# Two attention layers: batch statistics taken during layer 1, normalisation folded into the weights, last sums merged with the next batch's projections

### What does this kernel compute?

```python
# layer 0
xn = group_norm(x, gamma, beta)                  # 32 groups of 4 channels, over all 4096 positions
q, k, v = wq @ xn + bq, wk @ xn + bk, wv @ xn + bv       # 128 x 4096 each
weights = softmax(q.T @ k / sqrt(128), axis=-1)  # 4096 x 4096
x = x + wo @ (v @ weights.T) + bo
# layer 1
theta, phi, g = theta_w @ x + theta_b, phi_w @ x + phi_b, g_w @ x + g_b   # 64 x 4096 each
attention = softmax(theta.T @ phi, axis=-1)      # 4096 x 4096
out = x + W_w @ (g @ attention) + W_b
```

### What does the change do?

- During layer 1, each step brings one chunk of 512 columns of the next batch's input into the stage buffer `xs`, and VectorE takes its statistics (`B0`); the buffer is shared with the chunks that `g` is projected from.
- The input is no longer normalised. The gain is folded into copies of the three weight matrices (`wke`, `wqe`, `wve`), and the mean, by three products with those, into the biases of keys and query, and into a value bias `vbe` that reaches theta, phi, g and the output by further products. GpSimd's addition over the residual is gone.
- The last group's sums and the next batch's statistics, projections and first scores become one function, `turn`, with a list of its own for each engine. The output's projection uses the sums' banks (`pair`) instead of the score slots; keys, query and scores use the slots, all but one value projection too.
- Stores and loads of the residual go by quarters. After the last batch only the sums, output projections and stores are run. The orders inside layer 1 change in some places. The functions of layer 0's groups keep their orders.

```diff
-PE_ORDER = ('SSPPSPSP', 'TPSSPPSSP', 'PSSPPSSP', 'PGSSPSSPP')
+PE_ORDER = ('SSPPSPSP', 'TPSSPPSPS', 'PSSPSPPS', 'GPSSPSPSP')
-ACT_ORDER = ('E0 H6 E1 E2 H7 E3'.split(),
-             'T0 H6 E0 E1 E2 E3 H7'.split(),
-             'E0 E1 H6 E2 E3'.split(),
+ACT_ORDER = ('E0 H6 E1 E2 E3'.split(),
+             'T0 H3 H6 E0 H7 E1 E2 E3'.split(),
+             'H6 E0 E1 E2 E3'.split(),
              'H3 E0 E1 D0 E2 E3 D1 H6 H7'.split())
 DVE_ORDER = ('M0 M1 M2 M3'.split(),
-             'A0 T0 M0 M1 M2 M3'.split(),
-             'M0 M1 A1 M2 M3'.split(),
-             'A2 G0 M0 M1 D0 M2 M3 R0 D1 W0 A3 R1 W1'.split())
+             'A0 T0 M0 M1 M2 M3 B0'.split(),
+             'M0 M1 M2 A1 M3'.split(),
+             'G0 A2 M0 M1 M2 D0 M3 R0 D1 A3 W0 R1 W1'.split())
 POOL_ORDER = ('G0 L2 L3'.split(),
              'G0 L2 L3 L6'.split(),
-             'G0 L3'.split(),
-             'G0 L2 L3 T0 R0 R1'.split())
+             'G0 L3 L6'.split(),
+             'G0 L3 R0 T0 R1'.split())
+PE_TURN = "M P P P E P F P P P G O0 P K0 O1 P P P K1 P Q P K2 P S0 P K3 S1 P S2 O2 V0 V1 O3 S3 V2 V3".split()
+ACT_TURN = "H R H H H K0 H K1 H Q K2 E0 K3 E1 E2 V0 V1 E3 V2 V3".split()
+DVE_TURN = "C T N F B A0 A1 O0 O1 G K0 K1 Q K2 M0 K3 M1 R0 A2 A3 O2 M2 R1 R2 O3 V0 M3 V1 R3 V2 V3".split()
+POOL_TURN = "G0 L L G1 L L L G2 L L G3 L".split()
+OF_LAST = "PAOHL"
...
-            def x_chunks(b):
+            def x_chunks(b, following):
+                def stats_chunk(cols):
+                    sp.dma_start(xs[:, :], x[following, :, cols]).then_inc(s_stage, 16)
                 sp.wait_ge(s_x1, b * NG + NG)
+                stats_chunk(slice(0, N))
+                sp.wait_ge(s_bs, b * NG + NG + 1)
                 sp.dma_start(xs[:, :], xr[:, 0:N]).then_inc(s_xs, 16)
...
+                    if kind == "M":
+                        pe.wait_ge(s_mv, b + 1)
+                        pe.wait_ge(stats.s_free, stats.before)
+                        mm(stats.bank[:, 0:1], gmat[:, :], mv[:, 0:1], start=True, stop=True).then_inc(s_gm, 1)
...
+                    elif kind == "F":
+                        pe.wait_ge(s_fold, b + 1)
+                        mm(stats.bank[:, 1:2], wke[:, :], gmean, start=True, stop=True)
+                        mm(stats.bank[:, 2:3], wqe[:, :], gmean, start=True, stop=True)
+                        mm(stats.bank[:, 3:4], wve[:, :], gmean, start=True, stop=True).then_inc(s_fm, 1)
+                    elif kind == "G":
+                        pe.wait_ge(s_fb, b + 1)
+                        mm(stats.bank[:, 4:5], wph[:, :], vbe, start=True, stop=True)
+                        mm(stats.bank[:, 5:6], wth[:, :], vbe, start=True, stop=True)
+                        mm(stats.bank[:, CI:2 * CI], vbe.broadcast_to([P, P]), wg[:, :], start=True,
+                           stop=True).then_inc(stats.s_full, 1)
+                    elif kind == "P" and not first:
+                        if pvs % NT == 0 and pvs >= 2 * NT:
+                            pe.wait_ge(s_ofr, last * NQ + OUT_CREDIT + pvs // NT - 1)
+                        sum_tile(last, NG - 1, pvs)
+                        pvs += 1
+                    elif kind == "O" and not first:
+                        project_out(i)
+                    elif kind == "Q":
+                        qproj(homes["q", 0], xc[:, 0:N])
+                    elif kind == "S":
+                        if i == 0:
+                            home = homes["q", 0]
+                            pe.wait_ge(home.s_free, home.given_up)
+                        scores_0(homes["s", i], 0, i)
+                    elif kind in "KV":
+                        project(i, kind == "K")
...
-            def normalise(b, c):
-                dve.wait_ge(s_gain, b + 1)
-                cols = xc[:, c * QW:(c + 1) * QW]
-                dve.tensor_scalar(cols, cols, gmean, gain, ALU.subtract, ALU.mult).then_inc(s_xn, 1)
...
+                    elif kind == "F":
+                        dve.wait_ge(s_gain, b + 1)
+                        dve.tensor_scalar(wke[:, :], wk[:, :], gain, None, ALU.mult)
+                        dve.tensor_scalar(wqe[:, :], wqs[:, :], gain, None, ALU.mult)
+                        dve.tensor_scalar(wve[:, :], wvo[:, :], gain, None, ALU.mult).then_inc(s_fold, 1)
+                    elif kind == "B":
+                        dve.wait_ge(s_fm, b + 1)
+                        dve.tensor_tensor(kbe, kb, stats.bank[:, 1:2], ALU.subtract)
+                        dve.tensor_tensor(qbe, qb, stats.bank[:, 2:3], ALU.subtract)
+                        dve.tensor_tensor(vbe, vb, stats.bank[:, 3:4], ALU.subtract).then_inc(s_fb, 1)
...
-                    if not has_scores and q == NQ - 2:
-                        for c in range(NG):
-                            chunk_stats(b + 1, c)
-                        channel_stats(b + 1)
+                        if kind == "B":
+                            dve.wait_ge(s_stage, gi(16, 32))
+                            dve.bn_stats(bst[:, bass.ds(g + 1, 1), :].rearrange("p a s -> p (a s)"), xs[:, :]).then_inc(s_bs, 1)
...
-                pool.wait_ge(s_xr, b * 16 + 16)
-                pool.tensor_tensor(xr[:, 0:L], xr[:, 0:L], vb.broadcast_to([P, L]), ALU.add).then_inc(s_xb, 1)
```

More of the change, by code:

```diff
@@ L360, in build @@
         s_acc = [sem(f"acc_added{i}") for i in range(2)]
-        s_out = sem("stored")
+        s_out = [sem(f"stored{c}") for c in range(NQ)]
         class Groups:
@@ L598, in pv @@
                         pe.wait_ge(s_oev[q % 2], gi(2, CREDIT + q // 2))
+                    if first and n == 0:
+                        pe.wait_ge(s_ofr, b * NQ + OUT_CREDIT)
                     pe.wait_ge(s_lod, lo_count(gi, n))
@@ L767, in group_mean @@
[L767 to L785, removed]
+            def sum_tile(b, g, n):
+                gi = Groups(pe, b, g, NG)
+                q, t = n // NT, n % NT
+                a = pair[q % 2]
+                if t == 0:
+                    pe.wait_ge(s_acc[q % 2], gi(2, CREDIT + q // 2))
+                if not is_split(n):
+                    pe.wait_ge(s_gw, gi(NQ, q + 1))
+                    for c in range(2):
+                        ins = mm(a[:, c * N:(c + 1) * N], gwh[q % 2][:, t, :],
+                                 f[:, q, t, c * N:(c + 1) * N], start=(t == 0), stop=False)
+                    ins.then_inc(s_pvf, 1)
+                else:
+                    m = split_at(n)
+                    pe.wait_ge(s_g, gi(NQ, q + 1))
+                    pe.wait_ge(s_lo1[kind_at(n)], gi(N_BY[kind_at(n)], low_at(n) + 1))
+                    for part in (hlh, hll):
+                        for c in range(2):
+                            ins = mm(a[:, c * N:(c + 1) * N], ghl[q % 2][:, t, :],
+                                     part[m % HL_RING][:, c * N:(c + 1) * N],
+                                     start=False, stop=(t == NT - 1 and part is hll))
+                    ins.then_inc(s_pvs[m % HL_RING], 1)
@@ new lines, in turn, with project_out, project @@
+            def turn(b, first, more=True):
+                uses = Uses(pe, b)
+                stats = slot_home(uses, U_STATS)
+                homes = {(what, i): prologue_home(uses, b, what, i, place) for what, i, place in PROLOGUE}
+                pvs, last = 0, b - 1
+                def project_out(c):
+                    pe.wait_ge(s_acc[c % 2], last * (NG * 2) + (NG - 1) * 2 + c // 2 + 1 + CREDIT)
+                    for i in range(2):
+                        ins = mm(pair[c % 2][:, i * N:(i + 1) * N], wout[:, :],
+                                 acc[:, c * QW + i * N:c * QW + (i + 1) * N], start=True, stop=True)
+                    ins.then_inc(s_of, 1)
+                def project(c, is_k):
+                    home = homes["k" if is_k else "v", c]
@@ L791, in project @@
                             ins = mm(home.bank[:, i * N:(i + 1) * N].rearrange("p (a n c) -> p a n c", a=2, n=MT),
-                                     wk[:, :], spread[:, 2 * i:2 * i + 2], start=True, stop=True)
+                                     wke[:, :], spread[:, 2 * i:2 * i + 2], start=True, stop=True)
                     else:
+                        if home.before is None and not first:
+                            pe.wait_ge(s_ofr, last * NQ + OUT_CREDIT + NQ - 1)
                         for i in range(MT):
@@ L810, in _, with batch @@
+            turn(0, True)
+            def batch(b, more):
                 group_0(b, 0, True, False)
@@ L817, in _ @@
                 phi(b, 2)
-                iteration_1(b, -1, False, True)
+                iteration_1(b, -1, False)
                 with pe.Fori(0, NG - 1) as g:
-                    iteration_1(b, g, True, True)
-                iteration_1(b, NG - 1, True, False)
-                project_out(b, NQ - 1)
+                    iteration_1(b, g, True)
+                turn(b + 1, False, more)
+            with pe.Fori(0, B - 1) as b:
+                batch(b, True)
+            batch(B - 1, False)
         @block.scalar
```

(156 more changed lines are left out.)

317 lines of the change are left out of this document (126 added, 191 removed).

### What did one profiled run look like?

How to read it: one execution, slowest core, us unless ns; L and a number is a source line. 1 busy time by engine, 2 the same in 40 slices (tenths; PEclk the granted TensorE clock), 3 DMA queues, 4 the chain that set the end, 5 groups by cost and what they waited for, 6 DMA issues and landing times.

```text
span 3189.4 us, 41020 instructions
## 1 busy us (share of the span) xinstructions
PE 2942.5 (92%) x11280; PEld 2049.2 (64%) x11280; DVE 2318.1 (73%) x2655; ACT 2149.9 (67%) x3273; POOL 2340.4 (73%) x1621
## 2 busy tenths in 40 slices
PE   5999989999799998999979999899997999989998
PEld 3777765665577776566557777566655777756665
DVE  6888866665678886666667888666657788866665
ACT  3777767766377776777546777677655777767775
POOL 1889876777388898677737888866773898876666
PEclk9999999999999999999999999999999999999999
DMA  3777750000377775000147777400014677740001
GB/s 100 167 164 171 169 132 11 7 7 30 108 164 169 166 171 122 7 7 7 36 121 164 165 170 165 109 7 7 7 43 128 160 172 162 171 95 7 7 7 56
DMA packets 308149, 305.71 MB, mean 96 GB/s; under 512 B 36066, under 2 KB 298850, under 8 KB 307554
## 3 DMA queue, kind: packets, MB, share of 16 engines
q1 hardware_dynamic: 306816, 304.49, 39.8%
q10 hardware_dynamic: 1250, 0.23, 0.0%
HBM read 19.37 MB, written 8.39 MB: 9 GB/s over the span
## 4 chain that ended last, share of the span: by engine, by line
POOL 34%; PE 32%; issue 26%; ACT 3%; DVE 2%; SPq 1%; POOLq 1%; DMA 0%; ACTq 0%; DVEq 0%
POOL operands_r L1372 26%; PE bank_pair L720 12%; PE score_slot L661 11%; PE bank_pair L729 5%; ACT work L842 2%; POOL work L1389 2%; DVE st L1061 2%; POOL operands_r L1447 1%; POOL x_stage L1392 1%; POOL x_residual L1397 1%; SPq L519 1%; POOL x_residual L1486 1%; PE score_slot L700 1%; PE score_slot L708 1%; PE score_slot L575 1%
## 5 line engine op out<-in xcount | busy, mean ns | idle before, releaser
L575 PE MATMUL score_slot<-operands_r 128*128 128x512 f32 x3072 | 795.8, 400 | 77.9 <-ACT work L831 64.6
L1061 DVE TENSOR_REDUCE st<-score_slot 128x1 f32<-128x1024 f32 x488 | 581.1, 1221 | 306.1 <-PE score_slot L661 300.7
L1372 POOL TENSOR_TENSOR operands_r<-acc,operands_r 128x1024 fp32r<-128x1024 f32 x256 | 608.4, 2397 | 258.4 <-ACT operands_r L854 258.1
L842 ACT ACTIVATE work<-score_slot,st 128x1024 f32<-128x1024 f32 x488 | 543.9, 1115 | 351.4 <-DVE st L1061 304.2
L1098 DVE TENSOR_REDUCE st<-score_slot 128x1 f32<-128x1024 f32 x496 | 595.3, 1210 | 208.3 <-PE score_slot L575 204.6
L575 PEld LDWEIGHTS score_slot<-operands_r 128*128 128x128 f32 x3072 | 567.5, 190 | 256.2 <-ACT work L831 100.4
L1447 POOL TENSOR_TENSOR operands_r<-work,operands_r 128x1024 fp32r<-128x1024 f32 x256 | 604.5, 2380 | 128.6 <-ACT operands_r L923 128.6
L831 ACT ACTIVATE work<-score_slot,st 128x1024 f32<-128x1024 f32 x512 | 568.0, 1110 | 168.3 <-DVE st L1098 153.9
L1372 POOL TENSOR_TENSOR operands_r<-work,operands_r 128x1024 fp32r<-128x1024 f32 x256 | 607.3, 2395 | 93.5 <-ACT operands_r L854 93.3
L1055 DVE STREAM_TRANSPOSE work<-work 128x1024 f32<-128x1024 f32 x512 | 619.9, 1228 | 21.0 <-ACT work L831 11.6
L661 PE MATMUL score_slot<-operands_r 128*128 128x512 f32 x1952 | 546.0, 415 | 22.9 <-ACT work L842 11.1
(11 more groups left out here) (149 smaller groups left out, 2676.7 us busy)
## 6 DMA issues: line engine op xcount, KB each, us to landing
acc<-work SPq DMA_DIRECT2D x1024, 128.0 KB, 2.3
work<-work SPq DMA_DIRECT2D x1024, 128.0 KB, 2.3
work<-in_x SPq DMA_DIRECT2D x20, 512.0 KB, 5.8
x_residual<-in_x SPq DMA_DIRECT2D x4, 2048.0 KB, 7.8
x_stage<-x_residual SPq DMA_DIRECT2D x32, 256.0 KB, 2.3
out<-x_residual SPq DMA_DIRECT2D x16, 512.0 KB, 2.7
wk_sb<-wk_t ACTq DMA_DIRECT2D x1, 64.0 KB
setup_only<-wo_t ACTq DMA_DIRECT2D x1, 64.0 KB
```

The source lines that it names most:

```text
L575: ins = mm(s[:, c * N:(c + 1) * N], a[:, t * P:(t + 1) * P], kk[:, q * QW + c * N:q * QW + (c + 1) * N], start=first, stop=last)
L842: act.activation(f[:, q, t, :], home.bank[:, :], ACT.Exp, bias=nm1[:, q, t:t + 1], accum_out=z1[:, q, t:t + 1]).then_inc(home.s_free, 1)
L1061: dve.tensor_reduce(nm1[:, q, t:t + 1], home.bank[:, :], AXX, ALU.max, negate=True).then_inc(s_max1, 1)
L1372: pool.tensor_tensor(in_blocks(ptl[i]), swapped_pair(n), in_blocks(pth[i].bitcast(F32)), ALU.subtract).then_inc(s_lod, 1)
```

### How fast was the old version?

| what | us |
|---|---|
| time, median of 3 runs (lowest, highest) | 3193.75 (3192.45, 3193.78) |
| time of the profiled execution | 3191.12 |
| its span | 3189.4 |
| TensorE busy | 2942.5 (92%) |
| TensorE weight loads | 2049.2 (64%) |
| GpSimd busy | 2340.4 (73%) |
| VectorE busy | 2318.1 (73%) |
| ScalarE busy | 2149.9 (67%) |

### What was expected?

At each batch's end, the last sums (paced by GpSimd's low halves and TensorE) and the next batch's statistics, normalisation and projections run in series. Savings 39 + 4 + 3 - 3 = 43 us give 3150 us, between 3130 and 3172.

### What happened to the run time?

Change in run time: +0.64%.

The changed kernel takes 3213.4 us (median of 8 runs, 3203.0 to 3223.6); the kernel before took 3193.7 us beside it. The ratio is 1.0064 with a 95% interval of 1.0048 to 1.0080: it is slower by 0.6%. The profiled execution has a span of 3217.6 us, against 3189.4.

What follows compares the result with a forecast made beforehand.

Steps and rivals of the forecast that it cites:

- the new order inside layer 1: Moved sums inside the TensorE-bound layer 1, together with the new statistics chunk, may cost 3 us.
- strongest way to the other side: TensorE stalls 1 us in each of layer 1's 32 groups, shared slots return most turn gain: near 3204 us; slower 0.07.
- The statistics chunk inside layer 1: In layer 1, the new chunk was priced together with the moved sums: at most 3 us of cost.
- The gain of a turn: Between batches, projections placed between sums fill up to 13.1 us of TensorE's losses; 13 taken, 39 us for three.
- Waits that the forecast wanted to fill: In one turn, TensorE waits: weighted rows 2.0 us, low halves 1.8, statistics' bank 1.6, normalised input 3.0, value projections 0.9.
- The slow key projections: In a turn, eight key projections at 844 ns against 602 for the output's same shape: 1.9 us to gain.
- The start: GpSimd's 4096-wide bias addition, beside which a tiny VectorE instruction lasts 6.8 us, goes; mean products are new: 4 us saved.
- The end: The last output projection no longer waits 1.6 us for unneeded statistics, and its result follows: 3 us saved.

### Why was the prediction wrong?

The forecast was 3150 us, 43 less than before; the kernel took 3213, 20 more. Point by point:

- **The main cause is the new order inside layer 1, which the forecast priced at 3 us, the new statistics chunk included.** With the four new lists alone, nothing else changed, the kernel before became 31.7 us slower (3224.7 us); with the old lists put back, the changed kernel became 26 us faster (3187.3 us). A group took 40.2 us and not 39.2, and there are 32. The forecast called layer 1 TensorE-bound and put moving work inside it at next to nothing. TensorE was indeed busy for 38.8 of 39.2 us, but with the old order. Between a group's last score and the next group's first sum lies a chain of 4.1 us through VectorE, ScalarE and GpSimd, the same before and after. The old lists left two sums and two scores to run beside it, the new ones one sum and two scores, and TensorE waited 0.84 us there where it had waited 0.34. Putting only that end back won 0.3 of the 1.0 us a group (40.2 to 39.9), so the chain is shown for that part alone; why the other new places cost the rest is open. The forecast had named a stall of 1 us in each of 32 groups as its strongest way to the other side, and gave all ways to a slower kernel a chance of 0.07.
- **The statistics chunk inside layer 1** was rightly taken as nearly free: with the old lists and the chunk a group took 39.2 us.
- **The gain of a turn, the stretch from one batch's last sums to the next batch's first scores, was put at 13 us and came to 2.4 on average** (60.2 us before, 57.8 after). Waits that the forecast wanted to fill did go: for weighted rows (2.0 us), for low halves (1.8) and ahead of the first key projection (3.0). Two new costs came that it did not price. TensorE waited 7.0 us for three small scalings of the weights on VectorE, which took 2.3 us each where they take 0.3 alone, one beside each 2.3 us subtraction of GpSimd; and it waited 3.6 us for the statistics. The forecast had read the same slowing at the program's start (a 0.2 us instruction that lasted 6.8 beside GpSimd's long addition) and counted its end as a gain, but did not ask which new VectorE instructions would meet GpSimd in the turn. With ScalarE doing the scaling the turns fell to 50.2 to 51.8 us and the kernel by 19 us, to 3194.2. The Trainium skill says in SBUF — State Buffer, section Who interferes with whom, that VectorE's scalings and GpSimd can contend for a port pair, and that whoever comes first holds it for its whole instruction; the trace agrees, with 2.3 us against 0.3.
- **The slow key projections were read as a gain of 1.9 us a turn, and what made them slow only moved.** They took 844 ns because TensorE's mean granted clock was 0.58 over the first four of them, behind a wait; at full clock they took 592. After the change the clock fell behind the wait for the statistics and again, to 0.50 for 10 us, during the wait for the scalings. The eight sums at each place took 5.38 and 6.57 us, where eight took 3.60 at full clock, and the 32 plain sums of the turn 19.3 us where they had taken 15.3: twice the gain on the keys.
- **The loop over the batches was not in the sum, and one of the waits to be filled was probably its jump.** Before, the jump back to the loop's head lay between the last output projection and the first key projection. The profile puts TensorE's 3.0 us there down to the normalised input, and so did the forecast; but the first chunk was normalised at 812.65 us, its score slot was empty at 811.46, TensorE was free at 813.69, and the projection began at 816.64. The kernel before was not run with its batches written out, so this is a reading and not shown. After the change the jump stands between a turn and layer 0 with all operands ready: TensorE waited 2.4 us for nothing visible, ScalarE's first exponential waited 7.1 us, and layer 0 of batches 1 and 2 took 429.9 and 431.9 us. With the batches written out it took 425.9 and 425.5. In the Trainium skill, Advanced Engine Details and Errata, section Control Flow Timing, a compare and branch is about 0.1 us; the wait here is more than twenty times that, so it is not the branch instruction alone. What fills it no run shows.
- **The start** was put at 4 us and gave 6.6: the addition over the residual was gone, and the tiny instruction took 0.2 us and not 6.8.
- **The end** was put at 3 us. Layer 1 of the last batch and the end together grew by 6.0 us, with some 8 us of it the new order's (8 groups of 1.0 us), which leaves about 2 for the end.

With the old lists, ScalarE's scaling and the batches written out at once, and all else of the change in place, the kernel took 3157.2 us, 35 less than before, with turns of 50.3 us on average. So projections between the last sums, with no jump left, are worth about 9.8 us a turn, not the forecast's 13: TensorE still waits for the statistics (2.6 us), the scaled weights (1.7), and ahead of the output (1.8) and value projections (1.5). Part of the 9.8 us belongs to the written-out batches and not to the change's idea: with the loop kept and only the scaling on ScalarE the turns fell to 51.3 us on average, but layer 0 of batches 1 and 2 took 427.2 and 429.4 us, 3.2 and 3.7 more than before.

### What carries over to other kernels?

An engine that is 99% busy in a loop is not proof against reordering: time a new order alone before it goes in with other changes (here it cost 1.0 us in each of 32 groups). Look for the chain that leaves the engine and comes back (here from the last score through three engines to the next sum), and count how much of its own work is left to run beside that chain; putting that work back won 0.3 of the 1.0 us. When a small VectorE instruction on SBUF operands is put on the critical path, look at what GpSimd runs at that moment, and give it to ScalarE if GpSimd's instructions are long. When work is moved to fill a gap, ask what else lies in that gap: here it was probably the loop's jump back. When one group of matmuls runs slower than others of its shape, read the granted clock of that stretch first: here the loss did not vanish with the wait ahead of it but moved with the next long wait.

### What did the runs show of the hardware?

- A 128x128 scaling on VectorE took 0.27 to 0.44 us in a gap between GpSimd's subtractions of 2.3 us and 2.3 to 2.4 us beside one, one scaling to one subtraction; the same scaling on ScalarE took 0.39 us beside them.
- Whether they meet varied from turn to turn within one execution, which would fit the spread: the changed kernel's runs lie between 3203.0 and 3223.6 us, those with ScalarE scaling between 3188.7 and 3201.6. That this is the cause of the spread is not shown.
- In the first turn TensorE's granted clock fell from 1.00 to 0.50 (1.2 GHz) 4 us into a 7.0 us wait and stood there for 10 us. Eight sums took 6.57 us at this level and 3.60 us at full clock.
- The jump back to the head of a loop over whole batches cost layer 0 of batches 1 and 2 some 4.0 and 6.4 us, by the difference to the batches written out. TensorE's wait of 2.4 us and VectorE's of 2.2, for nothing that the profile shows, stand at the first of them.
